# A gated edge layer: rows added in PSUM by TensorE instead of by VectorE

### What does this kernel compute?

```python
out_src = Wh * attn_l
out_dst = Wh * attn_r
sigma = sigmoid(out_src[src] + out_dst[dst])
sum_sigma_h = segment_sum(Vh[src] * sigma, dst, num_segments=N)
sum_sigma = segment_sum(sigma, dst, num_segments=N)
h = Uh + sum_sigma_h / (sum_sigma + 1e-06)
...
H = gelu(xf @ W1 + b1)          # first half of the layer behind it
```

### What does the change do?

The gathered rows are added to the expanded ones in PSUM, by a product of the unit matrix with the first half of the gathered rows that accumulates into the same PSUM tile. That tile (`p_b`) is doubled. The sigmoid's PSUM output (`p_s`) and the SBUF tile of the sum (`tv`) are gone: ScalarE takes both sigmoids from `p_b`, the SBUF one first, and writes the other over its own input. VectorE has no addition any more and waits for the gathered rows at its multiplication. The products with zeros are gone. `expand` waits for the multiplication and the sigmoid of two groups before, in place of the addition of the group before.

```diff
+        p_b = [ps(f"p_b{k}", [P, H, D]) for k in range(2)]
-        p_b = ps("p_b", [P, H, D]); p_s = ps("p_s", [P, H, D])
...
@@ vector
-                    def add(g):
-                        v.wait_ge(arrived(g), landed(g))
-                        v.wait_ge(s_b, g + 1)
-                        if g >= 2:
-                            v.wait_ge(s_s, g - 1)
-                        nc.vector.tensor_tensor(tv[g % 2][:, 0:wide(g), :], rows(g)[:, :, 0:D], p_b[:, 0:wide(g), :], ALU.add).then_inc(s_t, 1)
-
                     def group(g):
-                        if g + 1 < NG4:
-                            add(g + 1)
                         if g + 2 < NG4:
                             masks(g + 2)
+                        v.wait_ge(arrived(g), landed(g))
                         v.wait_ge(s_s2, g + 1)
                         if g >= 2:
                             v.wait_ge(s_sg, g - 1)
-                        nc.vector.tensor_tensor(sv[g % 2][:, 0:wide(g), 0:D], rows(g)[:, :, D:2 * D], p_s[:, 0:wide(g), :], ALU.mult).then_inc(s_use, 1)
+                        nc.vector.tensor_tensor(sv[g % 2][:, 0:wide(g), 0:D], rows(g)[:, :, D:2 * D], p_b[g % 2][:, 0:wide(g), :], ALU.mult).then_inc(s_use, 1)
...
@@ scalar
                         act.wait_ge(s_t, g + 1)
-                        if g >= 1:
-                            act.wait_ge(s_use, g)
-                        nc.scalar.activation(p_s[:, 0:wide(g), :], tv[g % 2][:, 0:wide(g), :], ACT.Sigmoid).then_inc(s_s2, 1)
                         if g >= 2:
                             act.wait_ge(s_sg, g - 1)
-                        nc.scalar.activation(sv[g % 2][:, 0:wide(g), D:2 * D], tv[g % 2][:, 0:wide(g), :], ACT.Sigmoid).then_inc(s_s, 1)
+                        nc.scalar.activation(sv[g % 2][:, 0:wide(g), D:2 * D], p_b[g % 2][:, 0:wide(g), :], ACT.Sigmoid).then_inc(s_s, 1)
+                        act.wait_ge(s_s, g + 1)
+                        nc.scalar.activation(p_b[g % 2][:, 0:wide(g), :], p_b[g % 2][:, 0:wide(g), :], ACT.Sigmoid).then_inc(s_s2, 1)
...
@@ tensor
-                        if g >= 1:
-                            pe.wait_ge(s_t, g)
+                        if g >= 2:
+                            pe.wait_ge(s_use, g - 1)
+                            pe.wait_ge(s_s, g - 1)
+                        pair = 2 if wide(g) == H else 1
                         for j in range(H):
-                            t = nc.tensor.matmul(p_b[:, j % wide(g), :], ohT[g % 2][:, j * P:j * P + P], wrs[b % 3][:, j, :],
-                                                 start=(j < wide(g)), stop=(wide(g) == H or j == H - 1))
+                            t = nc.tensor.matmul(p_b[g % 2][:, j % wide(g), :], ohT[g % 2][:, j * P:j * P + P], wrs[b % 3][:, j, :],
+                                                 start=(j % pair == 0 if pair == 2 else j == 0), stop=False)
                         t.then_inc(s_b, 1)
+
+                    def gathered(g):
+                        pe.wait_ge(arrived(g), landed(g))
+                        for lo in range(0, wide(g), 2):
+                            hi = min(lo + 2, wide(g))
+                            t = nc.tensor.matmul(p_b[g % 2][:, lo:hi, :], C.ident[:, :], rows(g)[:, lo:hi, 0:D], start=False, stop=True)
+                        t.then_inc(s_t, 1)
...
                     def group(g):
                         if g + 2 < NG4:
                             expand(g + 2)
-                        if g == 1:
-                            pe.wait_ge(s_nil, 1)
-                        if 1 <= g % QC < 5:
-                            for n in range(4):
-                                nc.tensor.matmul(p_sg[g // QC % 2][:, :], nil[:, 0:P], nil[:, :], start=False, stop=False)
                         sums(g)
+                        if g + 2 < NG4:
+                            gathered(g + 2)
...
-                    expand(0)
-                    expand(1)
+                    for g in range(2):
+                        expand(g)
+                        gathered(g)
```

More of the change, by code:

```diff
@@ L2249, in stage_strips @@
         row = [sb(f"row{k}", [ST, H, P], BF16) for k in range(RR)]; ipt = sb("ipt", [ST, P]); ip = sb("ip", [ST, 1])
-        oh = [sb(f"oh{k}", [P, H, QP]) for k in range(4)]; nil = sb("nil", [P, 2 * D], BF16)
+        oh = [sb(f"oh{k}", [P, H, QP]) for k in range(4)]
         ohT = [sb(f"ohT{k}", [ST, H * P], BF16) for k in range(2)]
-        tv = [sb(f"tv{k}", [P, H, D]) for k in range(2)]; wrs = [sb(f"wrs{k}", [ST, H, D], BF16) for k in range(3)]
+        wrs = [sb(f"wrs{k}", [ST, H, D], BF16) for k in range(3)]
         sv = [sb(f"sv{k}", [P, H, 2 * D]) for k in range(2)]
@@ L2262, in stage_strips @@
         Gs = sb("Gs", [P, 1, 2 * D]); s_gs = sem("s_gs")
-        s_row = [sem(f"s_row{k}") for k in range(RR)]; s_ip = sem("s_ip"); s_wr = [sem(f"s_wr{k}") for k in range(3)]; s_oT = sem("s_oT"); s_nil = sem("s_nil"); s_oh = sem("s_oh"); s_b = sem("s_b"); s_t = sem("s_t")
+        s_row = [sem(f"s_row{k}") for k in range(RR)]; s_ip = sem("s_ip"); s_wr = [sem(f"s_wr{k}") for k in range(3)]; s_oT = sem("s_oT"); s_oh = sem("s_oh"); s_b = sem("s_b"); s_t = sem("s_t")
         s_s = sem("s_s"); s_s2 = sem("s_s2"); s_use = sem("s_use"); s_sg = sem("s_sg"); s_tot = sem("s_tot")
@@ L2468, in tail @@
                             nc.vector.tensor_tensor(C.lg[:, b, :], p_h[:, 512:512 + NE], bg[:, :], ALU.add).then_inc(s_lg, 1)
-                    nc.vector.memset(nil[:, :], 0.0).then_inc(s_nil, 1)
                     masks(0)
@@ L2474, in _ @@
                     nc.vector.tensor_reduce(sel[:, :], C.ident[:, :].rearrange("p (s e) -> p e s", e=QP)[:, 0:NE, :], AX.X, ALU.add).then_inc(s_wg, 1)
-                    add(0)
                     each_step(group, tail)
```

### What did one profiled run look like?

One profiled execution on the slowest core, in us unless ns is written; L12 is line 12 of the kernel. 1 busy time (PEld: TensorE's weight loads), 2 busy tenths in 40 slices (PEclk: granted clock), 3 DMA queues, 4 the chain that ended last, 5 costly groups with the idle time before them and its releaser, 6 DMA issues. The chain is left out here.

```text
span 3187.0 us, 51379 instructions
## 1 busy us (share of the span) xinstructions
PE 2578.8 (81%) x17974; PEld 1319.3 (41%) x17975; DVE 2438.7 (77%) x5295; ACT 1198.1 (38%) x2348; POOL 1306.0 (41%) x1551
## 2 busy tenths in 40 slices
PE   5888869999986999995899656776777677777488
PEld 3555534333352333344666331232333333333355
DVE  6988979999967999998433766777777777777367
ACT  5888840000020000002122114566666666666221
POOL 2666630000000000000460677777777777774055
PEclk8999989999998999995899887888888888888689
DMA  3000010000032000004241468888888888888243
GB/s 119 9 10 10 10 35 14 14 14 14 5 39 40 14 14 27 4 2 115 63 128 59 127 198 246 245 253 252 255 256 255 253 255 258 251 253 254 71 133 111
DMA packets 235587, 373.57 MB, mean 117 GB/s; under 512 B 83273, under 2 KB 165390, under 8 KB 233513
## 3 DMA queue, kind: packets, MB, share of 16 engines
q0 software_dynamic: 75536, 238.14, 25.0%
q1 hardware_dynamic: 156569, 128.66, 13.8%
q10 hardware_dynamic: 3200, 3.21, 0.3%
HBM read 324.84 MB, written 50.04 MB: 118 GB/s over the span
## 5 line engine op out<-in xcount | busy, mean ns | idle before, releaser
L1147 PE MATMUL dense_p_o<-dense_W,feat 128*32 128x512 f32 (+1 forms) x8400 | 880.9, 543 | 22.5 <-DVE dense_W L1089 22.3
L1089 DVE SCALAR_TENSOR_TENSOR dense_W<-layer_B,steep,cnt 128x512 f32<-128x512 f32 (+1 forms) x1400 | 848.7, 678 | 52.3 <-PE dense_p_o L1147 48.7
L2378 POOL DMA_INDIRECT Wd<-tab_d,ixq x544 | 525.7, 966 | 169.7 <-issue 165.1
L1147 PEld LDWEIGHTS dense_p_o<-dense_W,feat 128*32 128x32 f32 x8400 | 362.4, 109 | 511.8 <-DVE dense_W L1089 225.2
L1551 POOL MEMSET edst<- 128x782 int32 x1 | 0.8, 750 | 1007.2 <-POOLq L1190 1007.2
L2556 PE MATMUL strips_p_sg<-strips_sv,strips_oh 128*32 128x512 f32 x2000 | 320.6, 719 | 91.0 <-DVE strips_sv L2421 90.9
L2544 PE MATMUL strips_p_b<-strips_wrs,strips_ohT 96*128 96x256 bf16 x1000 | 173.4, 302 | 236.4 <-DVE strips_ohT L2392 215.1
L727 POOL TENSOR_SCALAR mix_L<-mix_back,encode_lowT 128x128 bf16<-128x128 f32 x392 | 242.2, 635 | 141.3 <-PE mix_p_c L887 141.2
L1104 ACT COPY dense_part<-dense_p_o 128x512 f32<-128x512 f32 (+1 forms) x42 | 19.6, 540 | 719.8 <-PE dense_p_o L1147 719.8
L2485 ACT ACTIVATE strips_p_s<-strips_tv 128x1024 f32<-128x1024 f32 (+1 forms) x250 | 225.2, 901 | 168.6 <-DVE strips_sv L2421 155.1
L2411 DVE TENSOR_TENSOR strips_tv<-Wd,strips_p_b 128x1024 f32<-128x1024 f32 (+1 forms) x152 | 175.6, 1155 | 114.8 <-DMA Wd<-tab_d,ixq 78.8
(11 more groups left out here) (483 smaller groups left out, 3822.7 us busy)
## 6 DMA issues: line engine op xcount, KB each, us to landing
strips_row<-dlr_d SPq DMA_DIRECT2D x250, 96.0 KB
ew<-in_ew SPq DMA_DIRECT2D x16, 1024.0 KB, 5.4
hx_d<-strips_hrow SPq DMA_DIRECT2D x25, 512.0 KB
layer_B<-rise_d SPq DMA_DIRECT2D x12, 1024.0 KB, 4.7
Wd<-tab_d,ixq POOLq DMA_INDIRECT x544, 4.1
Wd<-in_fWd SPq DMA_DIRECT2D x8, 1024.0 KB, 8.5
tab_d<-feat SPq DMA_DIRECT2D x50, 128.0 KB, 2.6
tab_d<-gated_in_rowg SPq DMA_DIRECT2D x25, 256.0 KB, 2.0
```

What stands on the lines that cost most here:

```text
L1089: o = nc.vector.scalar_tensor_tensor(out=out, in0=rise, scalar=C.steep[:, q * H + h:q * H + h + 1], in1=count, op0=ALU.max, op1=ALU.mult)
L1147: m = nc.tensor.matmul(p_o[c % 2][h * MT:(h + 1) * MT, a, 0:n], feat[:, q, h, lo:lo + MT], W[t % 2][:, h, 0:n], start=(q == 0), stop=(q == ...
L2378: gp.indirect_dma_start(out=G[n % RING][:, j, :], out_offset=None, in_=C.tab3[:, :], in_offset=bass.IndirectOffsetOnAxis(ap=index, axis=0) ...
```

### How long did it take before?

| what | value |
|---|---|
| median of 3 runs | 3,196.1 us (3,189.23 to 3,199.65) |
| the profiled execution's own time | 3,188.62 us |
| its span | 3,187.0 us |
| granted TensorE clock, mean of the span | 0.906 |
| busy: TensorE, VectorE, ScalarE, GpSimd | 81%, 77%, 38%, 41% |
| edge layer: first gather to last gather | 1,891.3 to 2,918.0 us |
| VectorE additions of wide groups on one part of the ring (L2411, x152) | 175.6 us busy; 114.8 us idle before them, 78.8 of it for gathered rows |
| VectorE multiplications of the same groups (L2421, x152) | 174.5 us busy; 55.5 us idle before them, 55.4 of it for ScalarE |
| TensorE products with zeros (L2567, x400) | 132.1 us busy |

### Did it help?

New time over old: 1.0414, so slower.

The changed kernel took 3,326.21 us (median of 8 runs, 3,324.14 to 3,331.41), the kernel before in the same comparison 3,195.2 us (8 runs, 3,188.38 to 3,200.47). The ratio is 1.0414, with a 95% interval of 1.0401 to 1.0426: the change costs about 131 us. The profiled execution has a span of 3,327.3 us, 140 us above the one of before, which ran some 7 us under its kernel's median.

What follows compares the result with a forecast made beforehand. TensorE's round trip was to replace the gathers as bound: 38 us of work plus 6 to 7 us of stalls, about 44.8 us a block against 41.1, 25 x 3.7 = 92 us more; forecast 3,290 us, range 3,190 to 3,390.

Steps and rivals of the forecast that it cites:

- the sum: Edge layer: about 44.8 us a block in place of 41.1, so 25 x 3.7 = 92 us more.
- Gathers as the bound before: Edge layer before the change: gather issue on GpSimd, 1.27 us each, sets 41.1 us a block; faster users bring nothing.
- The round trip as the new bound: Edge layer: each expansion waits for the multiplication two groups back, 3.7 us, slightly more than TensorE's own step.
- TensorE's own work of 38 us a block: Per block: 16 us expansion and sums, 15 us additions, about 6 us node layer; some 38 us of 41.1.
- The stalls of 6 to 7 us a block: Edge layer: VectorE's normalization chain and ScalarE's Gelu with table loads, no longer hidden, stall 6 to 7 us a block.
- The clock: Risk named for TensorE: at 0.88 of the clock instead of full, its work grows by several us a block.
- The ring only delays that: Edge layer: the twelve-deep ring only delays TensorE's round trip becoming the bound; no size given.

### Why was the prediction right, and where it was not?

The forecast was 3,290 us and slower, within 3,190 to 3,390 us. Measured were 3,326.21 us against 3,195.2 us: 131 us more, where the sum had said 92.

**The main cause.** The change lengthened the round trip between TensorE's in-order queue and ScalarE's and VectorE's. The expansion of a group now waits for the multiplication of two groups before, and that multiplication waits for both sigmoids instead of the first. So TensorE stands still wherever ScalarE or VectorE is late. The longest such place is one 0.37 us copy of transposed node rows, which stands ahead of the next sigmoids in ScalarE's queue: 3.79 us of wait once a block, and half the clock for the work behind it. With this copy alone moved behind the next group's sigmoids, and everything of the change kept, the kernel took 3,191.42 us against 3,190.17 us before, a ratio of 1.0003 (0.9993 to 1.0013). The sum closes: with the copy moved, blocks that no gather held up took 40.85 us; the wait of 3.79 us and 3.0 us of half clock on top make 47.6, and a block of the changed kernel took 47.8. With VectorE's addition and the products with zeros both put back but the new waits and order kept, the kernel took 3,327.49 us; but TensorE then stood before its expansions for some 171 us in a stretch of 500, where the changed kernel's stood for 81, so this shows what such waits can cost, and not that the changed kernel lost its time at the same places.

**Gathers as the bound before: right.** The step said that GpSimd's gathers, 1.27 us each, set the pace before, and that faster users would bring nothing. With the products with zeros taken out of the kernel before, TensorE's clock in the stretch from 2,400 to 2,900 us fell from 0.87 to 0.75 and the time stayed (ratio 0.9999, 0.9989 to 1.0008). With the copy moved, the changed kernel had VectorE busy for 52% of that stretch in place of 74% before, and was no faster than before. A block took 41.8 us, where the step had 41.1.

**The round trip as the new bound: right in kind, wrong in reach.** The forecast let each expansion wait for the multiplication two groups back, 3.7 us, slightly more than TensorE's own step, so that nothing could be hidden in any group. At the copy the trip from the start of the first sigmoid to the expansion took 3.48 us (2,404.57 to 2,408.05 us). But five of the ten expansions of a block did not wait at all, and with the copy moved TensorE was busy for 90% of the stretch and the gathers were the bound again, with the same round trip in every group.

**TensorE's own work of 38 us a block: right in size, wrong in its part.** A block of the changed kernel took 47.8 us (narrow groups of late blocks start at 2,947.91, 2,995.69 and 3,043.47 us); less 7.6 us of waits and 3.0 us of half clock, that leaves 37.2 us. But the step put the loss down to this work, which was to leave no slack. With half of the products with the unit matrix left out, 8 us a block less, the kernel took 3,322.66 us: nothing won. With all of them, and the copy moved, nothing was lost. What this queue needed was its waits taken away, not its work.

**The stalls of 6 to 7 us a block: right in kind, short in size.** The step had named the Gelu with its table loads and the normalization. They gave 1.66 us and 0.26 + 0.87 + 1.00 us, the square roots with their table loads counted with the normalization. The longest wait was not in the sum: the 3.79 us behind the copy. The trace of before already showed that ScalarE sat idle for about 7 us ahead of this copy, harmlessly, since TensorE waited only 2.21 us there. All waits came to 7.6 us. That this is near the 6 to 7 us put down is luck: the waits that had been named came to 3.8 us, and with these alone, the copy moved, the kernel lost nothing. The 37 us of work and the waits that had been named make 41 us a block, which is the pace of the gathers: no loss.

**The clock: the term that failed.** The sum was made at the full clock, and named the clock only as a risk. Behind the 3.79 us wait the changed kernel worked at half of it: the expansion took 1.01 us for 0.60, the sums 1.94 for 1.07, the products 3.69 for 1.98. The step takes 7.67 us, or 4.69 us where 16 products with zeros fill the wait, so this is 3.0 us a block (in one of the 23 blocks the step took 6.33 us). With the wait so filled the kernel took 3,257.6 us: 69 us less, about half of the loss. The block of that kernel, 44.8 us, is the very figure of the forecast, which is luck as well, as its waits were not those named. 44.8 + 3.0 = 47.8 us is the measured block, and 24 x (47.5 - 41.8) = 137 us the loss in the span. The Trainium skill, "TensorE: Matmul & The Clock Gate", Part 1: The HAM clock gate, says that TensorE's clock is throttled by default and that activity releases it, with two states only. The trace agrees: the expansion takes 1.01 us behind the wait and 0.60 us elsewhere, and the mean clock from 2,400 to 2,900 us is 0.99 with the copy moved and 0.92 with the wait.

**"The ring only delays that": right.** In the window from 2,100 to 2,200 us GpSimd still issued 79 gathers, from 2,400 us on 68 to 71 in 100 us, and after its last gather the changed kernel ran 298 us to its end in place of 269.

What stays open is how the round trip's cost divides between the place of the expansion and the order of the sigmoids. At the copy, the traces give 0.54 us to the one and 1.03 us to the other, of the 1.58 us by which TensorE's wait grew; no run parted them.

### What carries over to other kernels?

When a change moves work between engines, first write down what each in-order queue will now wait for, and look in the trace of before for harmless idle times (here 7 us of ScalarE ahead of a copy) that the new wait joins to the critical queue. A small operation that waits for another engine belongs behind the work that this engine waits for, not ahead of it; moving one 0.37 us copy brought back the whole 131 us here. Idle time of an engine, and a lower clock of it, cost nothing as long as another engine sets the pace: the kernel before had more of both on TensorE than the changed one. Before a full-looking engine is relieved, leave out part of its work as a test: here 8 us a block less gave nothing.

### What did the runs show of the hardware?

A wait of 3.79 us of TensorE was followed by about 6 us of work at half the clock (1.2 GHz): from 2,408.05 to 2,414.4 us, while the waits of 0.26 to 1.66 us in a later block left the expansions at 0.60 us, full clock. The length of the wait alone does not tell what follows: in the kernel before, an expansion behind 3.51 us took 1.03 us and one behind 3.54 us took 0.61 us. Products with zeros were worth 69 us where they filled the wait on the critical queue, and nothing in two other places: 3,187.76 us without them and 3,187.41 us with them in the kernel before, and 3,327.49 us with and 3,315.84 us without them in the kernel with VectorE's addition and the new waits, although they raised the clock there from 0.73 to 0.82. A kernel whose TensorE ran its edge layer at 0.75 of the clock was as fast as one at 0.87 and one at 0.99, as the gathers bound all three. The gathers themselves took 0.95 us and 0.30 us of issue at the median in these kernels, whether VectorE was busy for 52% or 74% of the time.
